# Top-two mixture: one block instead of two, and second biases by group of four batches

**Profiler page.** One profiled execution on the slowest core, in us unless ns is written; L12 is line 12 of the kernel. 1 busy time (PEld: TensorE's weight loads), 2 busy tenths in 40 slices (PEclk: granted clock), 3 DMA queues, 4 the chain that ended last, 5 costly groups with the idle time before them and its releaser, 6 DMA issues. The chain is left out here.

```text
span 2017.0 us, 67844 instructions
## 1 busy us (share of the span) xinstructions
PE 1676.7 (83%) x27632; PEld 1293.2 (64%) x27632; DVE 1311.1 (65%) x3420; ACT 1261.4 (63%) x2248; POOL 505.5 (25%) x734
## 2 busy tenths in 40 slices
PE   2999767765577699969997999986779999996898
PEld 2888656663233588856775666653457777775887
DVE  3788467776522567654445787767668888886565
ACT  2899334443222588838995666655657887872898
POOL 1122134444300422217885111111120000003000
PEclk9999768887699799979998999999989999996999
DMA  7000000000000100000000000000020000000000
GB/s 292 16 3 3 1 1 1 2 2 1 1 4 3 64 3 3 3 2 2 1 2 1 2 2 2 2 2 1 1 85 3 3 3 3 3 3 1 13 18 18
DMA packets 10003, 29.11 MB, mean 14 GB/s; under 512 B 2122, under 2 KB 6619, under 8 KB 8548
## 3 DMA queue, kind: packets, MB, share of 16 engines
q1 hardware_dynamic: 9268, 21.95, 2.9%
q10 hardware_dynamic: 432, 2.83, 0.4%
HBM read 22.68 MB, written 2.10 MB: 12 GB/s over the span
## 5 line engine op out<-in xcount | busy, mean ns | idle before, releaser
L354 DVE TENSOR_REDUCE a_mx<-a_s 128x8 f16<-128x1024 f32 x320 | 390.7, 1221 | 147.5 <-PE a_s L676 146.6
L516 ACT ACTIVATE big<-a_s 128x1024 f32<-128x1024 f32 x256 | 262.2, 1024 | 66.9 <-PE a_s L690 66.3
L690 PE MATMUL a_s<-negident,a_mx 128*128 128x128 f16 x2560 | 198.6, 221 | 0.0
L236 POOL COPY a_vx<-a_v 128x128 f32<-128x128 f32 (+1 forms) x128 | 35.4, 277 | 649.2 <-issue 612.4
L690 PEld LDWEIGHTS a_s<-negident,a_mx 128*128 128x128 f16 x2560 | 159.6, 100 | 22.5 <-issue 0.2
L1288 POOL TENSOR_TENSOR m_h_lo<-m_h,m_h_hi 128x512 f16<-128x512 f32 x128 | 145.6, 1158 | 54.4 <-ACT m_h_hi L1276 32.8
L676 PE MATMUL a_s<-a_kst,a_qst 32*128 32x128 f16 x2560 | 128.6, 218 | 26.3 <-ACT big L516 21.9
L704 PE MATMUL a_o<-big,a_vx 128*32 128x128 f32 x4096 | 138.4, 276 | 0.0
L676 PEld LDWEIGHTS a_s<-a_kst,a_qst 32*128 32x128 f16 x2560 | 74.6, 93 | 88.3 <-issue 60.2
L1313 DVE SCALAR_TENSOR_TENSOR x_all<-m_z_ps,m_wgt_s,x_all 128x128 f32<-128x128 f32 x256 | 72.1, 344 | 90.8 <-PE m_z_ps L1244 90.4
L684 PE MATMUL a_s<-a_qst,a_kst 32*128 32x128 f16 x2560 | 127.8, 218 | 0.7 <-DVE a_mx L354 0.6
(11 more groups left out here) (353 smaller groups left out, 5439.8 us busy)
## 6 DMA issues: line engine op xcount, KB each, us to landing
pool<-in_e_w SPq DMA_DIRECT2D x2, 2048.0 KB, 10.0
ctxT<-in_ctxT ACTq DMA_DIRECT2D x1, 2048.0 KB, 9.3
x_all<-in_x SPq DMA_DIRECT2D x4, 512.0 KB, 12.6
pool<-in_m_w SPq DMA_DIRECT2D x2, 1024.0 KB, 5.9
pool<-in_z_wa SPq DMA_DIRECT2D x1, 2048.0 KB, 7.9
pool<-in_z_wb SPq DMA_DIRECT2D x1, 2048.0 KB, 12.4
out<-z_o SPq DMA_DIRECT2D x32, 64.0 KB, 1.5
mats<-in_mats SPq DMA_DIRECT2D x1, 1472.0 KB
```

Source lines behind the costliest of these rows:

```text
L354: dve.tensor_reduce(mx[:, p % 2, :], s_ps[:, pair(p)].rearrange("p i j t -> p (i j) t"), AX.X, ALU.max).then_inc(mx_ready, 1)
L516: act.activation(pr[:, u if NH == 1 else p // 2, pair(p)], s_ps[:, pair(p)], ACT.Exp, scale=scale).then_inc(p_ready, 1)
L690: last = pe.matmul(s_ps[:, i, j, :], mx[:, p % 2, 4 * n + j:4 * n + j + 1].broadcast_to([P, P]), m["negident"][:], start=False, stop=True, ...
```

**Starting point.**

| what | value |
|---|---|
| time, median of 3 runs | 2019.64 us (2018.82 to 2021.23) |
| profiled execution: its time / its span | 2018.82 / 2017.0 us |
| TensorE busy | 1676.7 us, 83% of the span |
| VectorE / ScalarE / GpSimd busy | 1311.1 / 1261.4 / 505.5 us |
| weighted additions to x (line 1313) | 256 of 344 ns each |
| Gelu (line 1271) | 128 of 687 ns each |
| low parts on GpSimd (line 1288) | 128 of 1158 ns each |

**Computes.**

```python
probs = jax.nn.softmax(mla_out @ router_w + router_b, axis=-1)
topw, topi = jax.lax.top_k(probs, 2)
topw = topw / (topw.sum(-1, keepdims=True) + 1e-08)
combine = jnp.sum(jax.nn.one_hot(topi, 8) * topw[..., None], axis=-2)
h1 = jnp.einsum('bsd,edf->ebsf', mla_out, w1) + b1[:, None, None, :]   # f = 256
h1 = jax.nn.gelu(h1, approximate=False)
h2 = jnp.einsum('ebsf,efd->ebsd', h1, w2) + b2[:, None, None, :]
moe_out = jnp.einsum('bse,ebsd->bsd', combine, h2)
return hs + 0.3 * moe_out
```

**Patch.** The two blocks become one. TensorE's loop starts without waiting for the weights; the turning of the weights stands in the first group behind the up products of expert 4, and the four bias products of a group stand behind its up products of expert 6. VectorE chooses the experts first, then enters the loop; it copies the turned weights before the additions of expert 2 of the first group, and adds the four biases of a group in one operation over 512 columns behind the additions of expert 4. ScalarE's exponential stands ahead of the table load for Gelu. The loops of ScalarE and GpSimd are as before.

```diff
             @block.vector
 ...
-                dve.tensor_scalar(wgt_s[:], wgt[:], 1.0 / WS, None, ALU.mult)
-                dve.wait_ge(wT_done, 1)
-                dve.tensor_copy(wT[:], turn_ps[:, 0:2 * P].rearrange("p (h t) -> p h t", h=2)).then_inc(wT_ready, 1)
+                dve.tensor_scalar(wgt_s[:], wgt[:], 1.0 / WS, None, ALU.mult).then_inc(ws_ready, 1)
+                dve.wait_ge(ws_ready, 1)
+
+                def group(g, u, last=None):
+                    for e in range(E):
+                        n = E * g + e
+                        if n == 2:
+                            dve.wait_ge(wT_done, 1)
+                            dve.tensor_copy(wT[:], turn_ps[:, 0:2 * P].rearrange("p (h t) -> p h t", h=2)).then_inc(wT_ready, 1)
+                        dve.wait_ge(z_done, n + 1)
+                        wait(dve, z_added, n)
+                        if e == BIAS_AT - 1:
+                            dve.wait_ge(b_added, g + 1)
+                        for i in range(G):
+                            x = m["x"][:, G * g + i, :]
+                            w = wgt_s[:, G * g + i, e:e + 1]
+                            last_op = dve.scalar_tensor_tensor(x, z_ps[:, e % 2, i, :], w, x, ALU.mult, ALU.add)
+                        last_op.then_inc(z_added, 1)
+                        if e == BIAS_AT - 2:
+                            dve.wait_ge(b_done, g + 1)
+                            dve.wait_ge(z_added, n + 1)
+                            x = m["x"][:, G * g:G * g + G, :].rearrange("p i d -> p (i d)")
+                            dve.tensor_tensor(x, x, b_ps[:, u, :], ALU.add).then_inc(b_added, 1)
 ...
-        with nc.Block() as block:
 
             @block.tensor
             def _(pe):
                 pe.wait_ge(m["m_in"], 48)
 
-                for half in range(2):
-                    def bias(b, u, last=None):
-                        wait(pe, b_added, b + 16 * half - 1)
-                        pe.matmul(b_ps[:, u, 0:D], wT[:, half, :], m["m_b2"][:, b, :], start=True, stop=True)\
-                            .then_inc(b_done, 1)
-
-                    over_batches(pe, bias, 16)
+                def turn_weights():
+                    pe.wait_ge(w_ready, 1)
+                    for half in range(2):
+                        last = pe.transpose(turn_ps[:, half * P:(half + 1) * P],
+                                            wgt[:, 16 * half:16 * half + 16, :].rearrange("p b e -> p (b e)"), m["mat"]["ident"])
+                    last.then_inc(wT_done, 1)
+
+                def bias(g, u):
+                    wait(pe, wT_ready, 1)
+                    wait(pe, b_added, g - 1)
+                    for i in range(G):
+                        b = G * g + i
+                        last = pe.matmul(b_ps[:, u, i * D:i * D + D], wT[:, b // 16, :], m["m_b2"][:, b % 16, :], start=True, stop=True)
+                    last.then_inc(b_done, 1)
 ...
                     for e in range(E):
 
                         up(g, e)
+                        if g == 0 and e == 4:
+                            turn_weights()
+                        if e == BIAS_AT:
+                            bias(g, u)
                         if e >= 2:
                             down(g, e - 2)
 ...
             @block.scalar
             def _(act):
+                act.wait_ge(act_ready, 1)
+                act.activation(lg[:], lg[:], ACT.Exp).then_inc(exp_ready, 1)
                 act.preload_act_table(ACT.Gelu)
 ...
-            @block.vector
-            def _(dve):
-                for half in range(2):
-                    def bias(b, u, last=None):
-                        dve.wait_ge(b_done, b + 16 * half + 1)
-                        x = m["x"][:, b + 16 * half, :]
-                        dve.tensor_tensor(x, x, b_ps[:, u, 0:D], ALU.add).then_inc(b_added, 1)
-
-                    over_batches(dve, bias, 16)
-                dve.wait_ge(b_added, B)
 ...
```

More of the change, by code:

```diff
@@ L1131, in top_two_mixture @@
     WS = 64.0
+    BIAS_AT = 6
     with ExitStack() as ctx:
@@ L1158, in top_two_mixture @@
             sem("b_done"), sem("b_added"), sem("h_done"), sem("h_ready"), sem("z_done"), sem("z_added"))
-        hhi_ready, hlo_ready = sem("hhi_ready"), sem("hlo_ready")
+        hhi_ready, hlo_ready, ws_ready = sem("hhi_ready"), sem("hlo_ready"), sem("ws_ready")
         ln_ready, pow_ready, stats_ready, ln_steps = sem("ln_ready"), sem("pow_ready"), sem("stats_ready"), sem("ln_steps")
         with nc.Block() as block:
[L1165 to L1168, removed]
             @block.vector
@@ L1197, in _ @@
                 dve.wait_ge(w_ready, 1)
-                dve.tensor_scalar(wgt_s[:], wgt[:], 1.0 / WS, None, ALU.mult)
-                dve.wait_ge(wT_done, 1)
-                dve.tensor_copy(wT[:], turn_ps[:, 0:2 * P].rearrange("p (h t) -> p h t", h=2)).then_inc(wT_ready, 1)
-            @block.tensor
-            def _(pe):
-                pe.wait_ge(w_ready, 1)
-                for half in range(2):
-                    last = pe.transpose(turn_ps[:, half * P:(half + 1) * P],
-                                        wgt[:, 16 * half:16 * half + 16, :].rearrange("p b e -> p (b e)"), m["mat"]["ident"])
-                last.then_inc(wT_done, 1)
@@ L1210, in top_two_mixture @@
-        with nc.Block() as block:
+                dve.tensor_scalar(wgt_s[:], wgt[:], 1.0 / WS, None, ALU.mult).then_inc(ws_ready, 1)
[20 more added lines that the diff above has]
+                            dve.tensor_tensor(x, x, b_ps[:, u, :], ALU.add).then_inc(b_added, 1)
+                    dve.wait_ge(z_added, E * (g + 1))
+                    for i in range(G):
+                        last_op = dve.bn_stats(m["stats"][:, G * g + i, :], m["x"][:, G * g + i, :])
+                    last_op.then_inc(stats_ready, 1)
+                    if isinstance(g, int) and g == NG - 2:
+                        dve.wait_ge(stats_ready, NG - 1)
+                        moments(dve, m, Chain(dve, ln_steps), slice(0, 28))
+                        dve.sem_inc(ln_ready, 1)
@@ L1212, in _ @@
+                over_batches(dve, group, NG)
             @block.tensor
```

**Effect.** New time over old: 0.9971, so close to no change.

The kernel takes 2014.56 us (median of 7, 2012.83 to 2017.00) against 2019.64 before; the ratio is 0.9971, 95% interval 0.9960 to 0.9983. The profiled execution's time is 2012.83 us, its span 2010.7 us. In a second set of executions, 2013.89 us beside 2023.68, the ratio was 0.9959 (0.9942 to 0.9975).

The account below looks back on a forecast made before the run. Nothing useful was taken to overlap at the start, and TensorE to bound the loop (20.00 busy of 20 us). 26.5 - 4.5 - 8 = 14 us gained, 2019.6 to 2005.6; prediction 2005.5 us, range 2001.5 to 2010.0.

Parts of the forecast that it names:

- The first Gelu starts 26.5 us earlier: At the stage's start: the first Gelu waits only for exponential and table load, about 887.1 against 913.62, 26.5 us earlier.
- The half clock at the start costs 4.5 us: At the loop's start: TensorE at half speed sets the pace until its clock rises near 895 to 900; 4.5 us lost.
- The choice is over by the time TensorE comes to the turning of the weights, so no new wait: In the loop's first group: the choice, ready at 895.08, should be over when TensorE reaches the turned weights; no wait.
- The biases cost 8 us in the loop: Inside the loop: 64 records of bias products on TensorE, about 0.12 us each in a row, add 8 us, 10 at most.
- The sum: Over the whole kernel: 26.5 - 4.5 - 8 = 14 us gained, 2019.6 to 2005.6.

**Why the forecast had the right sign and the wrong size.**

The forecast was 2005.5 us, with 2001.5 to 2010.0 as the range; the kernel took 2014.56 against 2019.64 before, a gain of 5.1 us where 14 were forecast.

**The main cause.** The change put GpSimd's low parts beside VectorE's choice of experts. The choice grew from 10.9 to 18.3 us, TensorE came to the turning of the weights before they were ready, waited 4.20 and 1.14 us, lost its clock in the wait and ran the next 5.65 us at half (1.2 instead of 2.4 GHz). With the low parts of the first four experts left out (TensorE's products read the high part in their place, so its work was the same), the choice took 10.9 us, the wait and the second half-clock stretch were gone, the stage fell from 193.0 to 184.5 us and the kernel took 2000.8 us. In the kernel before, eight GpSimd subtractions added beside the choice sufficed to stretch it to 15.6 us and the time from 2019.2 to 2023.5.

The Trainium skill, page "SBUF — State Buffer", section "Who interferes with whom", says that a VectorE instruction with two SBUF inputs contends with a GpSimd instruction that reads SBUF, and that a reduction never does; the trace agrees: up to 1.27 us against 0.42, and 0.42 for the reductions. The loop's weighted additions read one of their two tensors from PSUM and stayed at 0.34 us each beside the same GpSimd work. One operation with a single SBUF tensor was stretched too: adding a constant to 128x32 elements took 1.14 us and not 0.18.

Step by step, from the start of the choice:

- *The first Gelu starts 26.5 us earlier.* Right: it moved from 29.2 to 2.7 us after the choice's start.
- *The half clock at the start costs 4.5 us.* Too much. The clock rose at about 889, 8.4 us after the stage's first product, and the down products of the second expert were done 25.2 us earlier than before (12.5 us after the choice's start, where their additions had begun at 37.7). So 1.3 us was lost. The forecast let the clock fall because TensorE idled in the choice; it had fallen before, at about 882.2 in the kernel before, where the attention's products with gaps between them ran until 882.87, and at about 879 in the kernel after.
- *The choice is over by the time TensorE comes to the turning of the weights, so no new wait.* This step failed. It took the choice's length, 10.9 us, from a trace in which GpSimd was idle. TensorE came to the turning 13.8 us after the choice's start; the choice took 18.3. At the additions of the sixth expert the lead was 15.6 us (48.3 to 32.6 us after the choice's start); with the 0.89 of one bias group added back, 16.5, so 25.2 - 16.5 = 8.7 us went to the wait and the clock. Filling the wait with idle products kept the clock at full and gave back 2.7 us of it.
- *The biases cost 8 us in the loop.* Nearly: 8 groups of 0.89, 7.1 us.
- *The sum.* 26.5 - 1.3 - 8.7 - 7.1 = 9.4 us, which is what the stage gained (202.3 to 193.0 us). Without the 8.7 it is 18.1, and the kernel without the low parts of the first four experts gained 17.8 in the stage. That the stage's 9.4 us came as near to the forecast's 14 as it did is luck: the half clock and the biases were put 4.1 us too high together, which hid nearly half of the wait.

**What was given back outside the stage.** The forecast took the rest of the kernel as fixed. But the hashed mixture two stages later, with the same code, took 128.4 and 127.1 us in two traces of the kernel after, and 120.6 in the one of the kernel before: two of its groups took some 17 us and not 13.5, with TensorE at half clock for 10.2 us on end. With about 1.5 us of clears added at that mixture's start it took 122.0 us, and the kernel 2010.4 instead of 2013.9. So the mixture's slower course accounts for much of what lies between the stage's 9.4 us and the measured 5.1. How much cannot be said to the us: stages ahead of the change differ by several us between executions, and against the other set of the kernel before, with its median of 2023.7, the gain is 9.8 us. Why the half clock lasts so long in just these groups is not shown.

The Trainium skill, page "TensorE: Matmul & The Clock Gate", section "HAM oscillation — how this bites in real kernels", tells of a kernel whose waits between bursts bring the half clock back again and again; the trace with the clears agrees, in which the clock fell to half for some 3 us in every group of the hashed mixture. Those short stretches cost little there, at 13.6 us a group; the two long ones of the kernel after cost 3.6 us each.

**The halves.** With the biases in the loop by group, but the choice ahead of it in a block of its own, the kernel took 2010.8 us (ratio 0.9947, 0.9927 to 0.9968), and the stage 194.5. So in the traces the overlap, as it stands, adds 1.6 us in the stage, and loses them and more in the hashed mixture (121.1 us with two blocks).

**What to carry to other kernels.**

Work that is moved beside another engine's chain changes that chain: before forecasting an overlap, look at which operands the two engines read, and price VectorE operations with two SBUF tensors at up to the length of the GpSimd instruction beside them (here up to 1.27 us beside GpSimd instructions of 1.2 to 1.4). A wait of TensorE costs twice when the clock falls in it, here 2.7 us beyond the wait. A change in one stage can go with a loss of the same size in a later stage with many short waits, so compare all stages of the two traces, not only the one that was edited.

**What the runs showed of the hardware that was not expected.**

- One small VectorE operation can cost three to six times its length beside GpSimd: 128x256 with two SBUF operands went from 0.42 to 1.27 us, one of 128x32 from 0.19 to 1.03, and adding a constant to 128x32, with one SBUF tensor, from 0.18 to 1.14. Over the whole choice the growth is 7.3 us.
- The time from TensorE's first product of the stage's loop or biases to the full clock differed: 9.5 us of bias products in turn with VectorE's additions before, some 15 us of the same products with GpSimd work beside the choice, 8.4 us of loop products with a gap of 0.72 us after, 2.7 us of loop products with two blocks. One figure read from one trace is no constant.
- Adding 1.5 us of clears ahead of a stage made the kernel 3.5 us faster, at a lower mean clock in that stage (0.84 against 0.86): seven half-clock stretches of some 3 us cost less than two of 10 us.
